# A bank for the projections, a new table of steps, and one conditional part in a fused transformer block

**Profile.** One profiled execution on the slowest core, in us unless ns is written; L12 is line 12 of the kernel. 1 busy time (PEld: TensorE's weight loads), 2 busy tenths in 40 slices (PEclk: granted clock), 3 DMA queues, 4 the chain that ended last, 5 costly groups with the idle time before them and its releaser, 6 DMA issues. The chain is left out here.

```text
span 852.2 us, 14656 instructions
## 1 busy us (share of the span) xinstructions
PE 755.4 (89%) x5521; PEld 376.2 (44%) x5521; DVE 449.8 (53%) x1155; ACT 601.5 (71%) x488; POOL 209.2 (25%) x184
## 2 busy tenths in 40 slices
PE   4988899899999999999988999999999999997881
PEld 3866343353343344334434433444434344456661
DVE  5785457546625643664663356514444353558770
ACT  3881778778877778887887788778786788852220
POOL 3034124203212212232321124102112112134340
PEclk9995999999998999999999899999999999999996
DMA  7025222211373120136220001633020110101100
GB/s 231 6 79 157 71 72 75 78 44 30 109 169 86 25 71 4 33 116 135 76 76 10 5 17 45 154 92 81 6 54 4 37 25 4 54 8 50 50 13 21
DMA packets 43943, 52.70 MB, mean 62 GB/s; under 512 B 10121, under 2 KB 28113, under 8 KB 43729
## 3 DMA queue, kind: packets, MB, share of 16 engines
q1 hardware_dynamic: 42032, 50.19, 22.0%
q10 hardware_dynamic: 1824, 1.41, 0.5%
HBM read 31.91 MB, written 19.40 MB: 60 GB/s over the span
## 5 line engine op out<-in xcount | busy, mean ns | idle before, releaser
L1192 ACT ACTIVATE weights<-f_scores 128x2048 f32<-128x2048 f32 x256 | 480.8, 1878 | 130.4 <-PE f_scores L886 124.3
L905 PE MATMUL f_acc<-weights,v_res 128*9 128x512 f32 x2048 | 272.8, 604 | 13.2 <-DVE weights L1532 11.7
L1532 DVE TENSOR_TENSOR weights<-weights,ediag 128x512 f32<-128x512 f32 x128 | 95.3, 746 | 134.9 <-ACT weights L1192 134.5
L991 PEld LDWEIGHTS f_bank_o<-w_out,f_hid 128*128 128x128 f32 x960 | 125.0, 202 | 55.4 <-issue 46.3
L991 PE MATMUL f_bank_o<-w_out,f_hid 128*128 128x128 f32 x960 | 145.2, 297 | 2.2 <-POOL f_hid L1230 1.6
L1230 POOL TENSOR_TENSOR f_hid<-f_hid,f_relu 128x512 f32<-128x512 f32 x56 | 77.1, 1380 | 205.9 <-DVE f_hid L1422 205.7
L1230 POOL TENSOR_TENSOR f_hid<-f_relu 128x512 f32<-128x512 f32 x56 | 60.9, 1090 | 232.0 <-ACT f_relu L1120 231.9
L886 PE MATMUL f_scores<-q_op,k_plain 29*128 29x512 f32 (+3 forms) x768 | 87.2, 443 | 25.6 <-ACT weights L1192 19.6
L886 PEld LDWEIGHTS f_scores<-q_op,k_plain 29*128 29x128 f32 x768 | 37.5, 183 | 144.3 <-ACT weights L1192 116.2
L1120 ACT ACTIVATE f_relu<-f_bank_h 128x512 f32<-128x512 f32 x110 | 65.4, 594 | 45.6 <-PE f_bank_h L860 41.4
L860 PE MATMUL f_bank_h<-xn_t,w_hi 128*128 128x512 f32 x224 | 83.4, 454 | 8.0 <-ACT f_relu L1120 6.0
(11 more groups left out here) (210 smaller groups left out, 718.8 us busy)
## 6 DMA issues: line engine op xcount, KB each, us to landing
q_parts<-f_parts SPq DMA_DIRECT2D x24, 256.0 KB, 3.0
k_parts<-f_parts SPq DMA_DIRECT2D x24, 256.0 KB, 3.0
q_op<-q_parts SPq DMA_DIRECT2D x48, 96.0 KB
k_full<-k_parts SPq DMA_DIRECT2D x48, 96.0 KB
k_plain<-k_parts SPq DMA_DIRECT2D x48, 96.0 KB
o_scratch<-f_o_out SPq DMA_DIRECT2D x128, 18.0 KB
x_ln<-in_L_attn_x_dram SPq DMA_DIRECT2D x8, 256.0 KB, 3.1
rope<-const_rope SPq DMA_DIRECT2D x1, 2048.0 KB, 10.9
```

The lines of the kernel that those rows point to most:

```text
L905: last = nc.tensor.matmul(acc[BLOCK * j:BLOCK * j + VW, :], v_res[:, c // HALVES, kt, col:col + VW], weights[:, n % 2, j, :], start=(kt == ...
L991: last = nc.tensor.matmul(out_bank(job)[:, t * P:(t + 1) * P], hid[:, m, t * P:(t + 1) * P], w_out[:, m, :], start=(m == 0 and t == 0), st ...
L1192: nc.scalar.activation(weights[:, n % 2, :, :], scores[:, :, :], ACT.Exp).then_inc(exps_done, 1)
L1532: v.tensor_tensor(at, at, ediag[:, GH * g:GH * (g + 1), :], ALU.mult).then_inc(diag_done, 1)
```

**Old kernel.**

| | before |
| --- | --- |
| median of 3 runs | 848.02 us (847.22 to 852.63) |
| the profiled execution, its own time | 854.09 us |
| its span in the trace | 852.2 us |
| TensorE matmul (PE) busy | 755.4 us, 89% |
| ScalarE (ACT) busy | 601.5 us, 71% |
| VectorE (DVE) busy | 449.8 us, 53% |
| GpSimd (POOL) busy | 209.2 us, 25% |
| mean granted TensorE clock | 0.957 of full speed |

**Task.**

```python
def ffn(x):                      # 8 experts, top 2 of one of 2 groups, and a shared part
    scores = sigmoid(x @ gate.T)
    sel, top = choose(scores + corr_bias)          # 2 of 8, normalised
    lat = x @ fc1_w.T
    routed = sum(top[e] * (relu2(lat @ w1[e].T) @ w2[e].T) for e in sel) @ fc2_w.T
    return routed + relu2(x @ up_w.T) @ down_w.T

def attn(x):
    q, k, v = split(x @ qkv_w.T)                   # 16 heads of 8
    q, k = rope(q), rope(k)
    w = softmax(q @ k.T * SCALE + alibi)
    return (w @ v) @ proj_w.T + proj_b

x = x + 0.5 * ffn(layernorm(x))
x = x + attn(layernorm(x))
x = x + 0.5 * ffn(layernorm(x))
```

**Change tried.** The q, k, V and norm products of the A jobs of chunks 2 to 7 are written to bank_h instead of bank_o. The waits that guard bank_h are written anew: all uses of the bank are sorted by step, and each waits until the use just before it has been read. PLAN is written anew from chunk 2 on; the number of steps falls from 524 to 510, and the job C 0 stands ahead of A 7. The flag that decides on the conditional parts is computed right after the last A job, goes through DRAM to one row instead of through TensorE, and is loaded in late steps into registers. The three conditional parts become the functions of one conditional part in the same block.

```diff
         def qk_bank(job, i):
-            return scores[:, 2] if job.wide and i % 2 else out_bank(job)
+            return scores[:, 2] if job.wide and i % 2 else side_bank(job)
         def v_bank(job):
-            return scores[:, 3] if job.wide else bank_o[:, :]
+            return scores[:, 3] if job.wide else bank_h[:, :]
+        def side_bank(job):
+            return out_bank(job) if job.head else bank_h[:, :]
...
+            def bank_h_read(use, job, i):
+                last, of, which = BEFORE_IN_H[use, job.index, i]
+                if last == "turn":
+                    pe.wait_ge(xt_ready, of.index + 1)
+                elif last == "hidden":
+                    pe.wait_ge(relu_ready, HT * of.index + which + 1)
+                elif last == "qk":
+                    pe.wait_ge(turn_ready, 4 * of.chunk + which + 1)
+                elif last == "value":
+                    pe.wait_ge(v_ready, of.chunk + 1)
+                elif last == "norms":
+                    pe.wait_ge(norms_read, 2 * of.chunk + which + 1)
+                elif last == "project":
+                    pe.wait_ge(merged, of.chunk + 1)
...
             def hidden(job, m):
-                if merges_before(at):
-                    pe.wait_ge(merged, merges_before(at))
-                if not job.wide:
-                    if m >= 1:
-                        pe.wait_ge(relu_ready, HT * job.index + m)
+                if not job.head and not (job.wide and m % 2):
+                    bank_h_read("hidden", job, m)
...
             for step in range(STEPS):
+                if step == JOBS[-1].coef:
+                    pe.wait_ge(judged, 2)
+                    flags["tensor"] = bound_flag(pe, env)
...
-            pe.wait_ge(judged, 1)
-            nc.tensor.transpose(bank_c[0:1, 0:HEADS], all_within[:, :], ident[0:HEADS, 0:HEADS]).then_inc(verdict, 1)
...
-    ("C", 4, dict(front=(448, 452, 453), norm=(455, 457, 463, 465), route=(466, 468, 469, 470, 471), coef=472,
-        hidden=(467, 468, 471, 475, 476, 478, 479, 480), spread=(476, 478, 479, 480),
-        outs=(469, 469, 470, 470, 474, 474, 477, 477, 479, 479, 481, 481, 482, 482, 483, 483), residual=484)),
-    ("C", 5, dict(front=(468, 472, 473), ... residual=498)),
-    ("C", 7, dict(front=(499, 502, 503), ... residual=523)),
+    ("C", 4, dict(front=(425, 428, 429), norm=(432, 434, 441, 443), route=(444, 445, 446, 447, 448), coef=449,
+        hidden=(445, 446, 451, 452, 455, 456, 457, 461), spread=(455, 456, 457, 461), outs=(447, 447, 448, 448, 453, 453,
+        454, 454, 458, 458, 459, 459, 460, 460, 465, 465), residual=466)),
+    ("C", 5, dict(front=(446, 449, 450), ... residual=483)),
+    ("C", 7, dict(front=(484, 488, 489), ... residual=509)),
...
-        exact_maxima(nc, sem, locals())
-        attention(nc, sem, locals())
-        second_pass(nc, sem, locals())
+def second_path(nc, sem, env, block, flags):
+    stages = [stage(nc, sem, env) for stage in (exact_maxima, attention, second_pass)]
+    met = sem("stage_met")
+    stored = env["second"]["res_stored"]
+    def run(engine, name):
+        if name not in flags:
+            engine.wait_ge(env["judged"], 2)
+            flags[name] = bound_flag(engine, env)
+        with engine.If(flags[name] == 0):
+            ...
+        if name == "sync":
+            engine.wait_ge(stored, 16 * len(JOBS))
```

More of the change, by code:

```diff
@@ L152, in program @@
         o_head = o_dram
+        within_dram = nc.dram_tensor("within_scratch", [HEADS, 1], F32)
+        second = {}
         rden_dram = nc.dram_tensor("rden_scratch", [BATCH * HEADS, SEQ], F32)
@@ L507 @@
[L507 to L538, removed]
@@ L567 @@
+    ("C", 7, dict(front=(484, 488, 489), norm=(491, 493, 494, 496), route=(497, 498, 499, 500, 501), coef=502,
+        hidden=(496, 497, 497, 498, 498, 504, 504, 505), spread=(504, 504, 505, 505), outs=(498, 498, 499, 499, 499, 499,
+        500, 500, 507, 507, 507, 507, 508, 508, 508, 508), residual=509)),
 )
@@ L574, with uses_of_bank_h @@
 STEPS = JOBS[-1].residual + 1
-def hidden_before(step):
-    return sum(at < step for job in JOBS for at in job.hidden)
-def turns_before(step):
-    return sum(job.turn < step for job in JOBS)
-def merges_before(step):
-    return sum(not job.first and job.project < step for job in JOBS)
+def uses_of_bank_h():
+    uses = []
+    for job in JOBS:
+        uses += [(job.hidden[m], 0, m, "hidden", job) for m in range(HT) if not (job.wide and m % 2)]
+        if not job.head:
+            uses.append((job.turn, 3, 0, "turn", job))
+            if job.first:
+                uses += [(job.qk[i], 1, i, "qk", job) for i in range(4)]
+                uses.append((job.value[0], 2, 0, "value", job))
+                uses += [(job.norms[side], 5, side, "norms", job) for side in range(2)]
+            else:
+                uses.append((job.project, 4, 0, "project", job))
+    return sorted(uses, key=lambda use: (use[0], use[1], use[4].index, use[2]))
+USES_OF_H = uses_of_bank_h()
+BEFORE_IN_H = {(use, job.index, i): (before[3], before[4], before[2])
+               for before, (_, _, i, use, job) in zip(USES_OF_H, USES_OF_H[1:])}
+VERDICT = FIRST_JOB[CHUNKS - 1].at["fill"] + 1
 def quad_of(n):
@@ L610, in fused, with first_path @@
 def fused(nc, sem, env):
+    with nc.Block() as block:
+        flags = first_path(nc, sem, env, block)
+        second_path(nc, sem, env, block, flags)
+def first_path(nc, sem, env, block):
     ident, earlier, corr = env["ident"], env["earlier"], env["corr"]
@@ L625, in fused @@
     RT = HT - ST
-    with ExitStack() as own:
+    flags, own = {}, ExitStack()
+    with own:
         def sb(name, shape, dt=F32):
@@ L851, in _ @@
                     token(job, step)
-            sp.wait_ge(res_stored, 16 * len(JOBS))
+            env["second"].update(res_stored=res_stored)
         @block.tensor
@@ L980, in outputs @@
                     before = JOBS[job.index - 1]
-                    if before.first:
+                    if before.head:
                         pe.wait_ge(norms_read, 2 * (before.chunk + 1))
+                    elif before.first:
+                        pe.wait_ge(xt2_ready, before.chunk + 1)
                 if side == 0:
@@ L1004, in query_key @@
                     pe.wait_ge(xt2_ready, job.chunk + 1)
-                elif not job.wide:
-                    pe.wait_ge(turn_ready, 4 * job.chunk + i)
-                elif i >= 2 or job.twin:
+                if not job.head:
+                    bank_h_read("qk", job, i)
+                elif i >= 2 or job.twin and i >= 1:
                     pe.wait_ge(turn_ready, 4 * job.chunk + i - 1)
@@ L1013, in value @@
                 if side == 0:
-                    if not job.wide:
-                        pe.wait_ge(turn_ready, 4 * job.chunk + 4)
+                    if not job.head:
+                        bank_h_read("value", job, 0)
                     elif job.twin:
@@ L1028, in norms @@
             def norms(job, side):
-                if side == 0:
-                    if not job.wide:
-                        pe.wait_ge(v_ready, job.chunk + 1)
+                if not job.head:
+                    bank_h_read("norms", job, side)
+                elif side == 0:
                     pe.wait_ge(turn_ready, 4 * job.chunk + 4)
@@ L1488, in largest_norms @@
                 dve.wait_ge(norms_made, 2 * job.chunk + side + 1)
-                v.tensor_reduce(norm_max[:, side, job.chunk:job.chunk + 1], out_bank(job)[0:HEADS, :], AX.X,
+                v.tensor_reduce(norm_max[:, side, job.chunk:job.chunk + 1], side_bank(job)[0:HEADS, :], AX.X,
                                 ALU.max).then_inc(norms_read, 1)
@@ new lines, in on_sync, with load, load_residual, store_qk @@
+        def on_sync(sp):
+            def load(c):
+                load_merge(sp, env, c)
+            def load_residual(c):
+                sp.dma_start(x[:, c.half], env["x_tiles"][c.n]).then_inc(x_loaded[c.half], 16)
+            def store_qk(c):
+                for side in range(2):
+                    sp.wait_ge(parts_ready[side], c.n + 1)
+                    for term in range(TERMS):
+                        low = term == (1, 2)[side]
+                        sp.dma_start(env["part_chunk"][side][c.batch, c.half][term],
+                                     parts[:, side, 1 if low else 0].bitcast(F32)).then_inc(parts_stored[side], 16)
+            def lead():
+                load_sums(sp, env, BATCH - 1)
+                store_reciprocals(sp, env, BATCH - 1)
+                sp.wait_ge(env["den_stored"], 16 * BATCH)
+            def body(c, end):
+                if not end and c.loads_ahead:
+                    sp.wait_ge(merged, c.n + 1)
+                    load(c.next(2))
+                sp.wait_ge(res_ready, c.n + 1)
+                sp.dma_start(env["out_tiles"][c.n], res[:, :, :]
+                             ).then_inc(res_stored, 16)
+            def tail(c):
+                sp.wait_ge(res_stored, 16 * CHUNKS)
```

(259 more changed lines are left out.)

1089 lines of the change are left out of this document (425 added, 664 removed).

**Outcome.** Run time went down by 5.1%.

The changed kernel took 807.39 us (median of 4 runs, 804.81 to 809.10) beside 850.33 us for the kernel before (4 runs): a ratio of 0.949, with a 95% interval of 0.944 to 0.954. That is some 43 us less, where I had forecast 22 us and a range that began at 813 us.

What follows compares the result with a forecast made beforehand. TensorE was taken to bound attention, and latency the feed-forward jobs after it. 848 - 26 (one job fewer after attention) + 14 (attention longer) - 10 (shorter end) = 826 us, range 813 to 841 us.

Steps and rivals of the forecast that it cites:

- The tail: Feed-forward jobs left after attention: the new table leaves one job fewer there, taking 25.85 us (26 in the sum) away.
- The end: Behind the last store: one conditional part instead of three, and an earlier flag, save 10 of 17.30 us.
- Attention: The 256 steps until about 757 us: the moved job's 21.5 us of TensorE work lengthens them by 14 us.
- The stall that I feared: In attention, 42 more bank_h uses stall TensorE about 1 us each: growth 56 us, total about 868 us (slower: 0.07).

**Why the prediction was wrong.**

I had forecast 826 us, as 848 - 26 + 14 - 10: the tail shorter by one feed-forward job, attention longer by most of that job's products, the end shorter.

- **The tail: right.** I took out the 25.85 us between the residuals of two jobs. One job fewer stands behind attention; the tail fell from 80.85 to 56.93 us, 23.9 us. With the last three jobs put back to their old steps the kernel took 833.5 us rather than 807.4.
- **The end: right in kind, too small.** I let 10 of 17.3 us go. With one conditional part and an early flag the stretch behind the last store fell from 17.72 to 3.95 us, by 13.8 us; with this part of the change alone the kernel took 834.4 us beside 849.9.
- **Attention: the step that failed.** I wrote that TensorE bounds attention, because it was busy for 571.72 of 611 us, and so let the moved job cost 14 of its 21 us there (I wrote 21.5 for the job; the fraction that I named gives 21.2). By the two traces attention became 5.8 us shorter, an error of 20 us; beside the kernel with the shorter end alone, whose attention took 663.1 us, it became 2.3 us shorter, an error of 16. That is most of the 18.6 us between forecast and time, and without it the time would lie in my range. A step is bounded by the round trip of exponentials (1.88 us) and next scores (0.61 us); under that floor of 2.49 us TensorE has room for other products at no price. Without the moved job attention took 663.3 us, with it 660.8; apart from steps at half clock the job lengthened the steps by 0.7 us in all. And 45 products for nothing, 12.9 us of TensorE work put into 15 empty steps, lengthened those by 2.3 us.
- **The clock: not in my sum.** In the two traces TensorE stood at half clock in 27 us of attention before, and the steps there were 14.4 us above the floor; after, in 7 us, with 2.4 us above it. That outweighed the 6.3 us by which the other steps grew, where the denser table put more into a step than fits (506.16 to 508.92 us in the changed kernel: 2.76 us, with 0.89 us of wait for scores). With the old table kept, two more kernels had 20.4 and 23.9 us at half clock: around steps 375 and 445 in all three traces, elsewhere in some and not in others. With products for nothing in 41 steps 3.4 us were left, with such products in 15 steps 10.2, in one trace each. So the empty steps probably have a part in it; but the same kernel also differs from execution to execution, and how many of the 12 us the new table accounts for stays open.
- **The stall that I feared: absent.** The further uses of the bank for hidden products could have stalled TensorE by about 1 us each. With the shorter end, the old table and the bank changed, the kernel took 834.8 us, beside 834.4 with the bank as it was; its trace has 2.0 us of waits in front of products into that bank.

The main cause, then, is that a job moved out of the latency-bound tail into steps of attention that had room under their floor: 26 us of the 43, by the kernel with the last three jobs put back (833.5 against 807.4 us); up to some 5 of the 26 may be the clock's, which fell in steps that the job had left and again in the tail. The shorter end is nearly all the rest, 15.5 us by the medians and 13.8 by the trace. The rest of the new table adds nothing that can be seen: with the last three jobs at their old steps it took 833.5 us, beside 834.4 for the shorter end alone. The new bank by itself is worth nothing that can be measured; it is there for the sake of the table.

A trap lay in the busy share of TensorE. The Trainium skill (Perfetto Trace Analysis, Identifying the Most-Contended Engine) says that matmul busy time is a poor measure of how near TensorE is to its limit, and that the arithmetic done, as a share of peak, and weight-load busy time are better ones. This case's trace agrees: in attention before, matmul is busy 620.9 of 666.6 us (93%), weight load 269.0 us (40%), and the 20 us of matmul time that left the tail (66.9 to 46.8 us) went in. The same page (Optimization Strategy) says that a gap that repeats can mean too few buffers for the next tile; here it is ScalarE's 0.61 us in each step at the floor, behind the one set of score banks. No run here tries a second set.

**What to carry to other kernels.**

Before pricing work that is moved into a pipelined stretch, look at the distances between starts of its leading instruction. If they bunch at one value (2.49 us here) that a chain of waits explains, work that fits under it is free, and only the part that exceeds it in a step is paid; a busy share of 93% does not say otherwise. The room is a step's own: one product for nothing in each of 26 steps that already had a small token made those steps 12.9 us longer. Skipped code and barriers behind the last store are worth as much per microsecond as any product, and are easier to read off: 17.7 us, of which 13.8 could go.

**What the runs showed of the hardware.**

TensorE's granted clock fell to half after stretches in which the engine had been mostly busy. In the kernel with the old table and the shorter end alone it fell at 484.9 us; in the 5 us before, TensorE was busy for 3.49 us and its two longest waits were 0.51 and 1.00 us, in the two steps after a turn (four 128 x 128 products with the identity); then the same weight products went from 1.05 to 1.90 us. TensorE's timeline there:

```profile
481.80 1.05 PE L927 MATMUL f_acc<-weights,v_res 128*9 128x512 f32 x8
483.85 0.39 PE L908 MATMUL f_scores<-q_op,k_plain 29*128 29x256 f32 x4 [1.00 <-ACT weights L1215]
...
485.56 1.90 PE L927 MATMUL f_acc<-weights,v_res 128*9 128x512 f32 x8
487.39 0.69 PE L908 MATMUL f_scores<-q_op,k_plain 29*128 29x384 f32 x4
```

The exponentials of the next step then started 3.84 us after the last (484.40 to 488.24), so at half clock the floor no longer hides TensorE. The Trainium skill (TensorE: Matmul & The Clock Gate, What's actually happening) says that the gate sets the clock by how busy TensorE has been. The traces agree as far as they go: with 71 products of a zero operand added in 41 steps attention had 3.4 us at half clock in place of 20.4, with 45 of them in 15 empty steps alone 10.2.
